# q and k kept in DRAM as row images of the stacks, loaded by quarters over 128 partitions; another order of loads in the joint stage

**Profile.** One profiled execution on the slowest core, in us unless ns is written; L12 is line 12 of the kernel. 1 busy time (PEld: TensorE's weight loads), 2 busy tenths in 40 slices (PEclk: granted clock), 3 DMA queues, 4 the chain that ended last, 5 costly groups with the idle time before them and its releaser, 6 DMA issues. The chain is left out here.

```text
span 2907.1 us, 50069 instructions
## 1 busy us (share of the span) xinstructions
PE 2222.9 (76%) x13868; PEld 1532.2 (53%) x13869; DVE 1451.5 (50%) x4515; ACT 959.7 (33%) x2012; POOL 644.2 (22%) x689
## 2 busy tenths in 40 slices
PE   2767787787778778677877878778856884799997
PEld 1434445454444545454454545445435773677776
DVE  4535545453545545354554535355335775455554
ACT  0223333333333333333323333233315552233332
POOL 0001001010100101010010101011012667576666
PEclk8558887877888787777879687777777897899999
DMA  4242222423222232422223242322014544344443
GB/s 110 47 66 60 38 59 37 77 61 54 59 37 59 37 71 55 65 59 37 59 37 64 46 71 62 45 59 30 16 32 140 164 160 146 119 143 139 133 138 105
DMA packets 150226, 217.96 MB, mean 75 GB/s; under 512 B 24734, under 2 KB 92368, under 8 KB 150096
## 3 DMA queue, kind: packets, MB, share of 16 engines
q1 hardware_dynamic: 129360, 160.79, 26.8%
q0 software_dynamic: 20736, 55.83, 5.6%
HBM read 125.01 MB, written 91.46 MB: 74 GB/s over the span
## 5 line engine op out<-in xcount | busy, mean ns | idle before, releaser
L584 ACT ACTIVATE probs<-scores_t 128x512 f32<-128x512 f32 (+1 forms) x896 | 438.6, 534 | 839.2 <-PE scores_t L858 525.1
L685 DVE CUSTOM_DVE_ANT_0 scratch<-scores,row_mask 128x128 f32<-128x128 f32 (+3 forms) x1024 | 469.1, 488 | 459.8 <-PE scores L842 453.9
L842 PE MATMUL scores<-k_stack,q_stack 50*128 50x128 f32 (+3 forms) x1024 | 315.7, 489 | 268.5 <-DMA k_stack<-stack_dram 169.3
L528 POOL TENSOR_SCALAR rstd<-mean_var 128x4 f32<-128x4 f32 x32 | 7.3, 228 | 1805.9 <-DVE mean_var L656 1805.9
L842 PEld LDWEIGHTS scores<-k_stack,q_stack 50*128 50x128 f32 x1024 | 154.0, 223 | 454.9 <-issue 216.5
L852 PE MATMUL scores_t<-q_stack,k_stack 52*128 52x512 f32 (+3 forms) x1024 | 219.3, 433 | 86.4 <-ACT probs L584 75.1
L869 PE MATMUL outs<-probs,v_ones 128*32 128x512 f32 (+3 forms) x2048 | 211.7, 513 | 0.9 <-ACT probs L584 0.9
L852 PEld LDWEIGHTS scores_t<-q_stack,k_stack 52*128 52x128 f32 x1024 | 108.5, 204 | 173.7 <-ACT probs L584 106.6
L1741 POOL DMA_INDIRECT e_base<-partial,e_rows x144 | 138.9, 965 | 59.4 <-issue 45.9
L577 ACT CAST feat_hi<-work 128x512 fp32r<-128x512 f32 x128 | 72.9, 587 | 231.5 <-PE work L811 231.5
L1797 DVE TENSOR_TENSOR e_hidden<-e_silu,e_ups 128x256 f32<-128x256 f32 x144 | 60.6, 421 | 160.8 <-ACT e_silu L1772 160.8
(11 more groups left out here) (282 smaller groups left out, 5240.0 us busy)
## 6 DMA issues: line engine op xcount, KB each, us to landing
stack_dram<-qk SPq DMA_DIRECT2D x64, 512.0 KB, 3.8
q_stack<-stack_dram SPq DMA_DIRECT2D x192, 128.0 KB, 6.9
k_stack<-stack_dram SPq DMA_DIRECT2D x192, 128.0 KB, 7.4
e_rows<-regions SPq DMA_DIRECT2D x144, 129.5 KB, 2.1
x_in<-in_x SPq DMA_DIRECT2D x16, 512.0 KB, 3.9
x_res<-in_x SPq DMA_DIRECT2D x16, 512.0 KB, 5.6
x<-x_out SPq DMA_DIRECT2D x32, 256.0 KB, 2.2
f_x_in<-x SPq DMA_DIRECT2D x16, 512.0 KB, 5.2
```

The costliest lines, as they stand in the source:

```text
L584: act.activation(bank_of(probs, it, exp_done, n)[:, 0:width], bank_of(scores_t, it, exp_done, n)[:, 0:width], ACT.Exp).then_inc(exp_done.s ...
L685: dve.tensor_tensor_reduce(out=scratch[:, s, 0:w], in0=scores[s][:, 0:w], in1=row_mask[:, T - w:T], scale=1.0, scalar=LOWEST, op0=ALU.add, ...
L842: pe.matmul(bank[:, 0:w], q_stack[base:base + MAX_ROW, pair, t * P:(t + 1) * P], k_stack[base:base + MAX_ROW, pair, 0:w], start=True, stop ...
```

**Timings so far.**

| what | us |
| --- | --- |
| median of three runs | 2904.73 |
| the profiled execution: its time, its span | 2908.95, 2907.1 |
| TensorE busy, matmuls (share of the span) | 2222.9 (76%) |
| VectorE busy | 1451.5 (50%) |
| ScalarE busy | 959.7 (33%) |
| GpSimd busy | 644.2 (22%) |
| wait before all row scores (L842) for k_stack | 169.3 |
| mean of one of GpSimd's indirect stores of rows (L1287, x128) | 1.029 |
| last of the sixteen pad stores of GpSimd (L1293) begins | 2474.11 |
| first load of rows by the experts begins | 2484.34 |

**Computes.**

```python
x = x + attn(layernorm(x))     # q, k, v with LoRA; s = q k^T / 4 + slope * (i - j), causal
x = x + xattn(layernorm(x), ctx)
x = x + ffn(layernorm(x))      # swiglu(x, sw1, sw2, sw3) + sum over top 2 of score * swiglu(x, w1[e], w2[e], w3[e])
```

**Change tried.** In DRAM, q and k are now stored as images of the stacks: row 4 d + r of a head holds part r of dimension d, and every fourth row (r = 3) is a constant, written once at the start. So there are three stores for q and three for k, of 512 KB each (before two and two), and the features of q and k are put in the order of the pairs on the host. The stacks are loaded by quarters of two pairs of heads, one DMA of 512 KB over 128 partitions for each of q and k: eight loads per batch in place of 24 of 128 KB. SyncE follows the list of pieces in its order. The first quarter's load is held until k is stored. Matmuls of scores take 64 rows in place of 50 or 52. In the joint stage x, the identity and the shared weights are loaded ahead of the tables, the first split of weights comes seven slots later, the last one behind the tables' computation, and the pad rows are stored by direct DMAs of SyncE.

```diff
-        stack_dram = nc.dram_tensor("stack_dram", (4, NC, HC, DH, T), F32, kind="Internal").ap()
+        images = {n: nc.dram_tensor(n + "_image", (NC, HC // 2, P, T), F32, kind="Internal").ap() for n in "qk"}
+        def image_rows(n, r):
+            return images[n].rearrange("m h (p r) t -> (h p) m r t", r=PARTS_OF_ROW)[:, :, r, :]
...
-                link(dve.memset(q_stack[:].bitcast(F32), 1.0))
-                link(dve.memset(k_stack[:].bitcast(F32), 1.0))
...
-                    sp.dma_start(stack_dram[n].rearrange("c h d t -> (h d) c t"), qk[n][:].bitcast(F32))\
-                      .then_inc(qk_stored.sem, 16)
...
-                for half in range(2):
-                    for r, (qn, kn) in enumerate(((0, 2), (1, 2), (0, 3))):
-                        row = HALF_ROWS * half + DH * r
-                        for stack, n in ((q_stack, qn), (k_stack, kn)):
-                            sp.dma_start(stack[row:row + DH, pairs, :].bitcast(F32),
-                                         stack_dram[n, half, pairs].rearrange("h d t -> d h t"))\
-                              .then_inc(stack_loaded[u].sem, 16)
+            def store_qk(it, w):
+                sp.wait_ge(work_free.sem, it.after(work_free, "project", 2 * w + 1))
+                for r, low in enumerate(((0, 1, 0), (0, 0, 1))[w]):
+                    sp.dma_start(image_rows("qk"[w], r), qk[2 * w + low][:].bitcast(F32)).then_inc(qk_stored.sem, 16)
+            def load_stacks(g):
+                pairs = slice(PAIRS_OF_QUARTER * g, PAIRS_OF_QUARTER * (g + 1))
+                for n, stack in (("q", q_stack), ("k", k_stack)):
+                    sp.dma_start(stack[:, pairs, :].bitcast(F32),
+                                 images[n].rearrange("m h p t -> p (m h) t")[:, pairs, :])\
+                      .then_inc(stack_loaded[g].sem, 16)
...
+                        store_qk(it, n // 2)
+                        if n == 3:
+                            sp.wait_ge(qk_stored.sem, it.after(qk_stored, "project", 3))
+                            stored = True
+                            for g in held_back:
+                                load_stacks(g)
...
+                    elif kind == "columns" and n % (COLS // QUARTERS) == COLS // QUARTERS - 1 and it.has("scale"):
+                        sp.wait_ge(scores_t_ready.sem, it.after(scores_t_ready, "columns", n))
+                        if stored:
+                            load_stacks(n // (COLS // QUARTERS))
+                        else:
+                            held_back.append(n // (COLS // QUARTERS))
...
-                        if n == 0:
-                            pe.wait_ge(stack_loaded[0].sem, it.after(stack_loaded[0], "turn_max0"))
+                        if n % HALF_OF_PAIRS == 0:
+                            g = n // HALF_OF_PAIRS
+                            pe.wait_ge(stack_loaded[g].sem, it.start(stack_loaded[g], 32))
...
             load_x(0)
-            consts = ((eye[:], a["eye"]), (router[:], a["router_w"].rearrange("(c p) e -> p c e", p=P)),
+            sp.dma_start(eye[:], a["eye"]).then_inc(eye_loaded, 16)
+            load_x(1)
+            load_weights(0)
+            consts = ((router[:], a["router_w"].rearrange("(c p) e -> p c e", p=P)),
...
             load_weights(NE - 1)
+            sp.wait_ge(pads_ready, 1)
+            for j in range(RK):
+                row = sp.value_load(pad_no[0:1, j:j + 1], min_val=0, max_val=PAD_ROWS)
+                sp.dma_start(regions[bass.ds(row, P), :], rows[0][:, j % E, :]).then_inc(pads_stored, 16)
+            sp.wait_ge(pads_stored, 16 * RK)
...
-            pool.wait_ge(pads_ready, 1)
-            for j in range(RK):
-                pool.indirect_dma_start(regions, bass.IndirectOffsetOnAxis(pad_no[:, j:j + 1], 0),
-                                        rows[0][:, j % E, :], None).then_inc(pads_stored, 16)
```

More of the change, by code:

```diff
@@ L37 @@
 HALF_ROWS = 64
-SPLIT_ROWS, BIAS_ROW, MAX_ROW = 48, 48, 50
-ALL_ROWS = 52
+PARTS_OF_ROW = 4
+CONSTANT = PARTS_OF_ROW - 1
+MAX_AT = 2
+QUARTERS = 4
+HALF_OF_PAIRS = 8
+PAIRS_OF_QUARTER = H // 2 // QUARTERS
 MASKED = -1.0e30
@@ L277, in attention @@
         prep_step = sem("prep_step")
-        stacks_filled = sem("stacks_filled")
-        alibi_rounded = sem("alibi_rounded")
-        alibi_placed = sem("alibi_placed")
+        constants_placed = sem("constants_placed")
         raw = {n: (x_in, x_norm, x_res, x_out)[j // 2][:, 2 * (j % 2):2 * (j % 2) + 2, :]
@@ L288, in attention @@
             lora_b = {n: probs[j][0:R, D:2 * D] for j, n in enumerate(("q", "k", "v"))}
-            alibi = probs[3][0:2 * H, :]
-            alibi_rows = qk[0][0:2 * H, 0, :]
             block = prep.enter_context(nc.Block())
@@ L311, in _ @@
                 sp.dma_start(scratch[:, 0, 0:2 * P], a["tri"]).then_inc(c_loaded, 16)
-                sp.dma_start(alibi, a["alibi"]).then_inc(c_loaded, 16)
                 sp.dma_start(o_tok[0:2 * 32, :, :], a["pick_max"]).then_inc(c_loaded, 16)
-                sp.wait_ge(stacks_filled, 1)
-                sp.wait_ge(alibi_rounded, 1)
-                for half in range(2):
[L318 to L323, removed]
+                for n in "qk":
+                    for m in range(NC):
+                        sp.dma_start(images[n][m].rearrange("h (p r) t -> (h p) r t", r=PARTS_OF_ROW)[:, CONSTANT, :],
+                                     a[n + "_constant"][m]).then_inc(constants_placed, 16)
+                sp.wait_ge(constants_placed, 4 * 16)
             @block.tensor
@@ L365, in _ @@
                 dve.wait_ge(w_loaded, 16 * 16)
-                dve.wait_ge(c_loaded, 16 * 10)
-                dve.tensor_copy(alibi_rows, alibi).then_inc(alibi_rounded, 1)
+                dve.wait_ge(c_loaded, 16 * 9)
                 dve.tensor_copy(eye_bf[:], eye[:])
@@ L406, in attention @@
         x_in_loaded = Signal(sem("x_in_loaded"), {"moments": 16})
-        qk_stored = Signal(sem("qk_stored"), {"project": 16})
-        stack_loaded = [Signal(sem(f"stack_loaded{u}"), {"turn_max0": 12 * 16}) for u in range(2)]
+        qk_stored = Signal(sem("qk_stored"), {"project": 24})
+        stack_loaded = [Signal(sem(f"stack_loaded{g}"), {"turn_max0": 2 * 16}) for g in range(QUARTERS)]
         max_loaded = [Signal(sem(f"max_loaded{u}"), {f"turn_max{u}": 4 * 16}) for u in range(2)]
@@ L439, in load_ctx @@
                 sp.dma_start(ctx_in[0:DC - P, 1, :], a["ctx"][b, P:DC, :]).then_inc(ctx_loaded.sem, 16)
[L441 to L444, removed]
-                    sp.dma_start(stack_dram[n].rearrange("c h d t -> (h d) c t"), qk[n][:].bitcast(F32))\
-                      .then_inc(qk_stored.sem, 16)
-            def load_stacks(u):
-                pairs = slice(HC // 2 * u, HC // 2 * (u + 1))
-                for half in range(2):
-                    for r, (qn, kn) in enumerate(((0, 2), (1, 2), (0, 3))):
-                        row = HALF_ROWS * half + DH * r
-                        for stack, n in ((q_stack, qn), (k_stack, kn)):
-                            sp.dma_start(stack[row:row + DH, pairs, :].bitcast(F32),
-                                         stack_dram[n, half, pairs].rearrange("h d t -> d h t"))\
-                              .then_inc(stack_loaded[u].sem, 16)
+            def store_qk(it, w):
[8 more added lines that the diff above has]
+                      .then_inc(stack_loaded[g].sem, 16)
             def store_max(it, u):
@@ L462, in store_max @@
                     for r in range(2):
-                        row, src = HALF_ROWS * half + MAX_ROW + r, 32 * r + HC // 2 * half
+                        row, src = HALF_ROWS * half + PARTS_OF_ROW * (MAX_AT + r) + CONSTANT, 32 * r + HC // 2 * half
                         sp.dma_start(q_stack[row:row + 1, HC // 2 * u:HC // 2 * (u + 1), :].bitcast(F32),
@@ L470, in iteration @@
                     load_x_in(0)
-                    store_qk(it)
+                    for w in range(2):
+                        store_qk(it, w)
                     sp.wait_ge(qk_stored.sem, it.after(qk_stored, "project", 3))
-                    for u in range(2):
-                        load_stacks(u)
+                    for g in range(QUARTERS):
+                        load_stacks(g)
                     load_ctx(0)
@@ L484, in iteration @@
                     load_x_in(it.batch + 1)
[L485 to L518, removed]
+                stored, held_back = not it.has("scale"), []
@@ new lines, in iteration @@
+                for kind, n in it:
+                    if kind == "project" and n % 2:
+                        if n == 1 and it.j:
+                            for g in (2, 3):
+                                sp.wait_ge(stack_loaded[g].sem, it.start(stack_loaded[g]))
+                                sp.sem_inc(sp_pause, 1)
+                        store_qk(it, n // 2)
[3 more added lines that the diff above has]
+                            for g in held_back:
+                                load_stacks(g)
```

(99 more changed lines are left out.)

2 lines of the change are left out of this document (removed).

**Estimate beforehand.** TensorE was taken to lead attention, its longest wait the 10.5 us for the stacks in fifteen batches. Savings of 155 (batches), 8 (prologue) and 20 us (joint stage) sum to 183 us, giving 2722 us; predicted 2725 us, range 2690 to 2775.

**Effect.** Run time went down by 8.2%.

The changed kernel takes 2669.59 us (median of four, 2662.87 to 2673.24) against 2905.55 us for the kernel before beside it; the ratio is 0.9181, 95% interval 0.9162 to 0.9201. It is faster by 238 us, where 183 us were forecast.

What follows compares the result with a forecast made beforehand.

Steps and rivals of the forecast that it cites:

- the middle of the joint stage: Joint stage, between its start and end pauses (241.3 us before): the prediction took nothing off it, forecast 0.
- The end of the joint stage: Pause of 55.8 us before the experts: moving sixteen pad stores from GpSimd's queue to SyncE should take 12 us off.
- The wait and what ends it: Before each batch's first row scores: 10.5 us for stacks loading at 117 GB/s; two 512 KB loads should need 5.4 us.
- The idle time of a batch: Wait before a batch's first row scores: 10.5 us should shrink to about 2 us, giving back 8.5 us in fifteen batches.
- So short a gap should leave the clock up: Behind each batch's remaining wait of about 2 us: TensorE's clock should stay up, giving 1.5 to 2 us more.
- Quarters: Stack loads in attention: first row scores need only two loads of 512 KB, 5.4 us; no separate gain priced.
- The start of the joint stage and of the kernel: Loading x, identity and weights ahead of eleven tables: 8 us off the joint stage's first pause; prologue's stack fills: 8 us.
- The way to the slower side: Stack loads: 2 KB pieces hold 117 GB/s, 1 MB needs 9 us, wait grows about 1 us; some 2930 us, slower 0.02.

**Why the prediction was right in its direction and short in its size.**

The main cause of the outcome: the wait for the stacks before the first row scores of each batch, 169.3 us in all, is gone but for 11.3 us, and with it the half clock behind it. The stacks come at 348 to 377 GB/s by loads over 128 partitions, where loads into sixteen moved 115 to 121 GB/s, and the first row scores need only the first 1 MB of them. With the new attention alone the kernel took 2729.04 us, 0.9377 of the kernel before, so some 181 of the 238 us are the attention's. The forecast was 2725 us (2690 to 2775), and the kernel took 2669.59 us.

Two steps of the prediction failed. It took nothing from the middle of the joint stage, which became 23.6 us shorter, and it priced the clock behind the wait at 1.5 to 2 us per batch, where 3.5 us came back, some 25 us more in fifteen batches. The end of the joint stage adds 8.5 us.

- **The wait and what ends it: right.** The prediction took 117 GB/s for the rate of loads into sixteen partitions and over 300 GB/s for loads over 128. The changed kernel loads at 348 to 377 GB/s with the DMA engines as full. That the transfer and not the issue was the limit is seen in the kernel before: the last of a half's twelve loads was issued at 1040.16 us, and the full engines went on at 115 to 121 GB/s until 1048 us. With the same images, bytes and order, but loads of 64 KB into sixteen adjacent partitions, the changed kernel again filled the engines at 121 to 123 GB/s, waited 79.0 us for the stacks and took 0.9522 of the kernel before; a part of that is the issue of sixteen DMAs, 7.3 us per quarter, where two take 0.9 us. The Trainium skill ("SBUF — State Buffer", section on the DMA port swizzle) says that a transfer's bandwidth depends on how many of the 16 ports its partitions reach, 4 of them for partitions 0 to 15, with 104 GB/s measured; the traces agree in kind and have more, 115 to 123 GB/s, with several such loads in flight. The ports themselves were not tried here: the same loads into every eighth partition were held by their issue (0.635 us each, 103 GB/s), so adjacent partitions, few partitions and small DMAs are not told apart by a run. Size alone is not the reason: at the end of the joint stage DMAs of 129.5 KB over 128 partitions (pad stores and GpSimd's scatters) ran at 198 to 238 GB/s with full engines.

```profile
1040.16 0.43 SPq L455 DMA_DIRECT2D k_stack<-stack_dram  x1
```

```profile
1046.00:1048.00 2.00, 0.00 (x0) 0.00 (x0) 0.00 (x0) 0.00 (x0) 0.00 (x0) 0.50 1.05 115
```

```profile
2223.00:2225.00 2.00, 0.00 (x0) 0.00 (x0) 0.00 (x0) 0.00 (x0) 1.40 (x2) 0.50 1.11 229
```

- **The idle time of a batch: right in size, by another way.** The wait of 10.5 us was to shrink to about 2 us, so 8.5 us per batch were to come back; idle time in the batches fell by 131.4 us, 8.8 us each. But the 2 us at the first row scores did not remain. TensorE now stops some 1.5 us for the stored row maxima 10 us before them (28.7 us in all in the batches, for 10.6), a wait that the prediction did not have, and is so much later at the row scores, when the load has landed: in a batch at the full clock the two loads are issued at 1066.72 us and the row scores start at 1072.28 us. What left the one wait is in part in the other, so the near agreement of 8.8 and 8.5 us is partly luck. The loads of the row maxima stand behind the q stores on SyncE's queue: the last of them has been issued 5.6 us after the first q store, where it was 4.3 us with one store fewer. That this is the cause of the new wait was not tested.
- **"So short a gap should leave the clock up", priced at 1.5 to 2 us per batch: mis-sized.** The clock is worth 52.6 us in the fifteen batches, 3.5 us each: the same matmuls, 1464.7 us for 1517.3. With 43 matmuls put into the wait of the kernel before, and its loads as slow as ever, the kernel took 2864.1 us, 42 us less, and its own matmuls 44.8 us less. The prediction went by the 5 us at the half clock behind the wait. Nor does a short gap always leave the clock up: behind the new waits of about 1.5 us it fell in five batches of fifteen, and with a second quarter of the stacks waited for in the changed kernel (2.5 us on average, 2751.75 us) 32.2 us of idle time brought 50.4 us of slower matmuls. The Trainium skill ("TensorE: Matmul & The Clock Gate", section on HAM oscillation) describes waits for data between blocks of matmuls that start each block at the lower clock; the traces agree, with 0.50 behind a pause of 4.30 us, and here that clock cost more than the pauses.
- **Quarters: left out of the sum, and needed.** The prediction counted 1 MB for the first row scores and did not price the 2 MB that a half now has. Waiting for both quarters cost 81 us. Each of the two, the fast loads and the small first load, is worth less alone than the 184 us of the batches: with fast loads and both quarters waited for they are 101.4 us shorter than before, and with the small first quarter in sixteen slow DMAs 80.8 us.
- **The middle of the joint stage: a term put at nothing.** The prediction read two pauses at the stage's ends and took nothing from the 241.3 us between them. They became 217.7 us. Before, each expert's weights were loaded in the slot in which ScalarE splits them, and ScalarE waited 33.6 us for them in six places; the change loads them a group ahead. With only that undone the middle lasted 235.4 us, ScalarE waited 27.4 us, and the kernel took 2692.13 us. The load one ahead is part of the change, and the term was missing.
- **The end of the joint stage: right mechanism, too small.** 12 us were expected off it and 20.5 us came. The last scatter of rows ended about 23 us after the last sum of the shared expert in both kernels (2454.6 after 2431.5 us, 2228.1 after 2204.6 us). Before, GpSimd's sixteen pad stores came behind it, from 2454.9 us to 2475.1 us, and now SyncE's sixteen take 18.04 us from 2207.96 us, all of it before the last scatter at 2227.09 us. The pad stores' 20.2 us are gone whole; the prediction let 8 of them remain.

```profile
2207.96 18.04 SPq L1267 DMA_DIRECT2D regions<-rows  x16
...
2227.09 0.96 POOL L1299 DMA_INDIRECT regions<-rows,slot_no  x1 [0.30 <-issue]
```

- **The start of the joint stage and of the kernel: right.** 8 us were expected off each; 10.4 us came at the joint stage, and 6.6 us before the first row scores with 2.3 us in the rest of attention.
- **The way to the slower side** was that pieces of 2 KB, not the number of partitions, hold the loads at 117 GB/s. The changed kernel moves pieces of 2 KB at 348 GB/s and more: it did not happen.

So the idle time's share (131 us for the 128 us forecast in the batches) was met, and the 63 us by which the spans beat the forecast are the clock (about 25 us), the middle of the joint stage (23.6 us), its end (8.5 us) and some 6 us in small terms.

**What to carry to other kernels.**

Where the DMA engines are full and the GB/s are a third of what another stretch moves, look at the partitions of the transfer: one DMA of 512 KB over all 128 moved three times what DMAs of 64 or 128 KB into sixteen adjacent ones did, and it also saves issue. A wait of TensorE is to be priced with the matmuls behind it: compare the busy time of the same matmuls at both clocks over the whole loop, as pauses of 2.5 us on average cost as much clock as those of 10 us. And when a diff moves loads ahead of their use, add up the waits for them over the stage, and not only its longest pause: six waits of at most 7.1 us were worth more than the start.

**What the runs showed of the hardware.**

- DMAs of 64 KB into every eighth partition take 0.635 us each to issue on SyncE's queue, those into sixteen adjacent partitions 0.47 us. The first kept the DMA engines busy for 0.41 of the time at 101 to 105 GB/s, which is what their issue allows; the second, allowed 140 GB/s by their issue, came to fill them at 121 to 123 GB/s.
- A pause of 4.30 us was followed by some 6 us at the half clock. Pauses of about 1.5 us (row maxima) were followed by a stretch with 0.50 in five batches of fifteen and left the clock at 1.00 in ten; 2.1 us more idle time per batch cost 3.4 us of matmul time per batch (50.4 us in fifteen).
- With TensorE kept busy by 43 matmuls per batch whose results are not used, the kernel with the slow loads ran 42 us faster than without them.
